# A graph network kernel on one core: x2's load ahead of chunk 1's adjacency, x2's sums turned in 32x32 blocks by VectorE, and a last chunk in halves

### What is the reference?

```python
def attention(h, adj, W, a):              # 4 heads of 32 features
    hp = (h @ W).reshape(n, H, FH)
    s = einsum('nhf,hf->hn', hp, a[:, :FH]); d = einsum('nhf,hf->hn', hp, a[:, FH:])
    e = leaky_relu(s[:, :, None] + d[:, None, :], 0.2)
    e = where(adj > 0, e, -inf)
    return elu(einsum('hij,jhf->ihf', softmax(e, axis=2), hp).reshape(n, H * FH))

def conv(x, a, eps, W, b):                # 3 layers of 128 x 128
    ax = a @ x
    h = ax + (1.0 + eps[0]) * ax
    for i in range(3):
        h = relu(h @ W[i].T + b[i])
    return h

x = _layernorm(x + attention(x, adj, W, a))
both = concatenate((conv(x, adj, eps1, W1, b1), conv(x2, adj, eps2, W2, b2)), axis=1)
x = _layernorm(x + both @ Wm.T + bm)
```

### Which lines change?

GpSimd waits for all of `x2` before it issues chunk 1's adjacency loads. VectorE turns x2's sums in blocks of 32x32 after it has evacuated a chunk; the store, now 16 transfers of 32 partitions, puts every block in its place, so that what is loaded back is already turned; ScalarE reads it from `x2s` in place of PSUM and `turn_x2_sums` is gone. The layers stand after other groups of the gathers. The last chunk leaves the common loop: its layers for x2 run between the groups of its own gather, and the rest is done in two halves of 256 rows, rectified by ScalarE and VectorE, each half merged, normalised and stored by itself (the second on ScalarE's queue).

```diff
             def store_x2_sums(n):
-                sp.wait_ge(dve_evac, n * K + K)
-                sp.dma_start(x2s_dram[n].rearrange("p (k f) -> p k f", k=K),
-                             sums[:, :, AX:ACC]).then_inc(x2s_stored, 16)
+                sp.wait_ge(x2_blocks, n + 1)
+                for ib in range(NB):
+                    for fb in range(NB):
+                        sp.dma_start(
+                            x2s_dram[n][fb * Q:(fb + 1) * Q, :].rearrange("f (k i) -> f k i", k=K)[
+                                :, :, ib * Q:(ib + 1) * Q],
+                            x2_turned_sums[ib * Q:(ib + 1) * Q, :].rearrange("f (k n) -> f k n", k=K)[
+                                :, :, fb * Q:(fb + 1) * Q]).then_inc(x2s_stored, 16)
 
...
             load_x2_sums(NC - 1, 1)
+            def x2_sums_used(p):
+                sp.wait_ge(hid_ready, p * (2 * L + 2) + 2)
+
             for r in range(2):
-                sp.wait_ge(gin_done, r + 1)
+                x2_sums_used(r)
                 load_x2_sums(r, r)
...
             pool.wait_ge(s_first_sums, 1)
+            pool.wait_ge(x2_landed, 16 * NB)
             load_chunk(1)
...
-            def turn_x2_sums(p, par):
-
-                pe.wait_ge(x2s_landed[par], p * 8 + (16 - 8 * par))
-                for k in range(K):
-                    mm = pe.transpose(ps[:, 2 * par + 1, k * P:(k + 1) * P], x2s[:, par, k, :], ident[:])
-                mm.then_inc(gin_done, 1)
-
...
+            gather(2, 0, gin_masks[2], (ring_landed[0], 16),
+                   dict(zip((0, 1, 2, 3, 5, 6, 7), layers(0) + layers(1)[:L])))
+            gather(3, 1, gin_masks[3], (ring_landed[1], 16),
+                   dict(zip((0, 2, 4, 6, 7), layers(1)[L:] + layers(2))))
+            for p in range(4, NC - 1):
+                gather(p, p % 2, gin_masks[p % 2], (mask_landed[p % 2], (p // 2 - 1) * 16),
+                       dict(zip((1, 3, 5, 7), layers(p - 1))))
+
+            def last_x2_layer(l):
+                pe.wait_ge(last_x2_hid, l + 1)
+                pe.matmul(ps[:, 7, :], wt[:, L + l, :], hid[:, 6 + l % 2, :],
+                          start=True, stop=True).then_inc(last_x2_mlp, 1)
+
+            def last_layer(l):
+                for half in range(2):
+                    pe.wait_ge(last_hid[half], l + 1)
+                    pe.matmul(ps[:, 4 + half, 0:CH // 2], wt[:, l, :], hid[:, 4 + l % 2, last_cols[half]],
+                              start=True, stop=True).then_inc(last_mlp[half], 1)
+
+            def last_merge(half, q):
+                for k in range(K // 2):
+                    mm = pe.matmul(ps[:, half, k * F:(k + 1) * F],
+                                   hid[:, 4 + 2 * q + L % 2, (half * K // 2 + k) * P:(half * K // 2 + k + 1) * P],
+                                   wt[:, 2 * L + q, :], start=(k == 0 and q == 1), stop=(q == 0),
+                                   skip_group_check=True)
+                return mm
+
+            rest = layers(NC - 2)
+            between = [rest[0], None, rest[1], lambda: last_x2_layer(0), rest[2], rest[3],
+                       lambda: last_x2_layer(1), lambda: last_x2_layer(2)]
+            wait_apart(pe, [(mask_landed[1], ((NC - 1) // 2 - 1) * 16),
+                            (hid_ready, (NC - 1) * (2 * L + 2) + (2 - 2 * (2 * L + 2)))])
+            for c in range(NC):
+                mm = add_neighbours(c, 1, gin_masks[1])
+                if c == NC - 1:
+                    mm.then_inc(last_gathered, 1)
+                if c != 1:
+                    between[c]()
+            last_layer(0)
+            pe.wait_ge(last_x2_hid, L + 1)
+            for half in range(2):
+                last_merge(half, 1)
+            last_layer(1)
+            last_layer(2)
+            for half in range(2):
+                pe.wait_ge(last_hid[half], L + 1)
+                last_merge(half, 0).then_inc(last_merged[half], 1)
...
+                    if q == 1:
+                        act.wait_ge(x2s_landed[par], n * 8 + (16 - 8 * par))
+                    act.activation(hid[:, 2 * q, :],
+                                   ps[:, 2 * par, :] if q == 0 else x2s[:, par].rearrange("p k f -> p (k f)"),
+                                   ACT.Copy, scale=gain[:, q:q + 1]).then_inc(hid_ready, 1)
                 for l in range(L):
                     for q in range(2):
...
+            layer(0)
+            act.wait_ge(x2s_landed[1], 16 * (NC // 2))
+            act.activation(hid[:, 6, :], x2s[:, 1].rearrange("p k f -> p (k f)"), ACT.Copy,
+                           scale=gain[:, 1:2]).then_inc(last_x2_hid, 1)
+            layer(1)
+            last_x2_layer(0)
+            layer(2)
+            act.wait_ge(o_var, NC - 1)
+            act.activation(std[:, 0:K], moments[:, :, 1], ACT.Sqrt, bias=ln_eps[:, 0:1]).then_inc(o_std, 1)
+            last_x2_layer(1)
+            last_x2_layer(2)
+            act.wait_ge(last_gathered, 1)
+            for half in range(2):
+                act.activation(hid[:, 4, last_cols[half]], ps[:, 2, last_cols[half]], ACT.Copy,
+                               scale=gain[:, 0:1]).then_inc(last_hid[half], 1)
+            for l in range(L):
+                act.wait_ge(last_mlp[0], l + 1)
+                act.activation(hid[:, 4 + (l + 1) % 2, last_cols[0]], ps[:, 4, 0:CH // 2], ACT.Relu,
+                               bias=bias[:, l:l + 1]).then_inc(last_hid[0], 1)
+            for half in range(2):
+                act.wait_ge(last_var[half], 1)
+                act.activation(std[:, last_k[half]], moments[:, last_k[half], 1], ACT.Sqrt,
+                               bias=ln_eps[:, 0:1]).then_inc(last_std[half], 1)
+            act.wait_ge(last_o_ready[1], 1)
+            for b in range(NB):
+                act.dma_start(out_v[last_c, b][:, K // 2 * F:K * F],
+                              res[b * Q:(b + 1) * Q, 2, last_k[1], :].rearrange("p k f -> p (k f)")
+                              ).then_inc(last_stored, 16)
...
+                wait(dve, x2s_stored, n * 256)
+                dve.wait_ge(dve_evac, n * K + K)
+                dve.transpose(x2_turned_sums[:].rearrange("p (k n) -> p k n", k=K),
+                              sums[:, :, AX:ACC]).then_inc(x2_blocks, 1)
...
+            for l in range(L):
+                dve.wait_ge(last_mlp[1], l + 1)
+                dve.tensor_scalar(hid[:, 4 + (l + 1) % 2, last_cols[1]], ps[:, 5, 0:CH // 2],
+                                  bias[:, l:l + 1], 0.0, ALU.add, ALU.max).then_inc(last_hid[1], 1)
+            cen, o = res[:, 0], res[:, 2]
+            dve.wait_ge(o_ready, NC - 1)
+            for half in range(2):
+                ks = last_k[half]
+                dve.wait_ge(last_merged[half], 1)
+                link(dve.tensor_tensor(cen[:, ks, :], ps[:, half, 0:K // 2 * F].rearrange(
+                    "p (k f) -> p k f", f=F), xs[:, last_c * K + ks.start:last_c * K + ks.stop, :], ALU.add))
+                for k in range(ks.start, ks.stop):
+                    last = dve.bn_stats(stats[:, k, :], cen[:, k, :])
+                link(last)
+                for k in range(ks.start, ks.stop):
+                    last = dve.bn_aggr(moments[:, k, :], stats[:, k, :])
+                last.then_inc(last_var[half], 1)
+            dve.wait_ge(out_stored, (NC - 1) * 16 * NB)
+            for half in range(2):
+                ks = last_k[half]
+                dve.wait_ge(last_std[half], 1)
+                link(dve.reciprocal(rstd[:, ks], std[:, ks]))
+                for k in range(ks.start, ks.stop):
+                    last = dve.tensor_scalar(o[:, k, :], cen[:, k, :], moments[:, k, 0:1], rstd[:, k:k + 1],
+                                             ALU.subtract, ALU.mult)
+                last.then_inc(last_o_ready[half], 1)
```

More of the change, by code:

```diff
@@ L113, in gat_gin_resnorm_kernel @@
         rstd = sb("rstd", [P, NT], F32)
+        x2_turned_sums = sb("x2_turned_sums", [P, K * F], F32)
         third_part = sb("third_part", [P, GROUP * H * G], F32)
@@ L176, in gat_gin_resnorm_kernel @@
         mask_stored = [sem(f"mask_stored{r}") for r in range(2)]
+        x2_blocks = sem("x2_blocks")
         x2s_stored = sem("x2s_stored")
         x2s_landed = [sem(f"x2s_landed{r}") for r in range(2)]
-        ring_landed = sem("ring_landed")
+        ring_landed = [sem(f"ring_landed{r}") for r in range(2)]
         mask_landed = [sem(f"mask_landed{r}") for r in range(2)]
@@ L244, in gat_gin_resnorm_kernel @@
         o_ready = sem("o_ready")
+        last_x2_hid = sem("last_x2_hid")
+        last_x2_mlp = sem("last_x2_mlp")
+        last_gathered = sem("last_gathered")
+        last_hid = [sem(f"last_hid{half}") for half in range(2)]
+        last_mlp = [sem(f"last_mlp{half}") for half in range(2)]
+        last_merged = [sem(f"last_merged{half}") for half in range(2)]
+        last_var = [sem(f"last_var{half}") for half in range(2)]
+        last_std = [sem(f"last_std{half}") for half in range(2)]
```

(83 more changed lines are left out.)

### What does the profiler show before the change?

How to read it: one execution, slowest core, us unless ns; L and a number is a source line. 1 busy time by engine, 2 the same in 40 slices (tenths; PEclk the granted TensorE clock), 3 DMA queues, 4 the chain that set the end, 5 groups by cost and what they waited for, 6 DMA issues and landing times.

```text
span 726.5 us, 17008 instructions
## 1 busy us (share of the span) xinstructions
PE 673.9 (93%) x7153; PEld 554.3 (76%) x7153; DVE 527.1 (73%) x876; ACT 523.6 (72%) x742; POOL 225.2 (31%) x237
## 2 busy tenths in 40 slices
PE   4444999999999999999999999999999999999985
PEld 4344998998999999999999999999974544455442
DVE  3898989999999999899899799898974020111112
ACT  2797999999989989998999999898522232322312
POOL 4500504558535519408435053251320000000000
PEclk9867999999999999999999999999999999999998
DMA  8999599509609807904921000000042113444001
GB/s 175 105 178 228 49 156 164 57 16 218 75 2 216 90 2 198 109 2 163 113 32 60 2 17 2 2 31 1 2 157 105 30 40 120 145 144 145 12 4 29
DMA packets 33062, 61.67 MB, mean 85 GB/s; under 512 B 4576, under 2 KB 26464, under 8 KB 30560
## 3 DMA queue, kind: packets, MB, share of 16 engines
q0 software_dynamic: 18432, 16.79, 24.9%
q1 hardware_dynamic: 14560, 43.85, 17.9%
HBM read 94.11 MB, written 16.84 MB: 153 GB/s over the span
## 4 chain that ended last, share of the span: by engine, by line
PE 73%; ACT 14%; DMA 6%; issue 3%; DVE 2%; POOL 1%; SPq 0%; DVEq 0%; ACTq 0%
PE ps L604 26%; PE ps L614 23%; PE ps L649 16%; ACT ring L719 13%; PE ps L631 6%; DMA mask<-in_L_gnn_x_dram 3%; DMA mask<-in_adj_dram 2%; PE ps L639 2%; POOL mask L459 1%; DMA xs<-in_x_dram 1%; PE ps L657 0%; ACT parts L726 0%; DVE stats L1168 0%; DVE parts L937 0%; DVE ring L1035 0%
## 5 line engine op out<-in xcount | busy, mean ns | idle before, releaser
L719 ACT ACTIVATE ring<-s_all,dbig 128x512 fp8e4<-128x512 f32 x589 | 431.1, 855 | 24.4 <-PE ps L604 24.4
L604 PE MATMUL ps<-parts,ring 128*128 128x132 f16 x4096 | 415.9, 223 | 29.5 <-DVE ring L1035 28.0
L614 PE MATMUL ps<-parts,maskT 128*128 128x260 f16 (+1 forms) x2048 | 387.7, 271 | 0.0
L604 PEld LDWEIGHTS ps<-parts,ring 128*128 128x128 fp8e4 x4096 | 324.2, 98 | 55.5 <-issue 30.4
L1053 DVE TENSOR_SCALAR ring<-s_all,dneg 128x512 uint8<-128x512 f32 x435 | 227.9, 618 | 18.3 <-PE ps L604 18.2
L614 PEld LDWEIGHTS ps<-parts,maskT 128*128 128x128 fp8e4 x2048 | 162.5, 98 | 0.0
L1035 DVE TENSOR_TENSOR ring<-ring,maskT 128x2048 int32<-128x2048 int32 x64 | 150.9, 2359 | 2.5 <-ACT ring L719 2.5
L1164 DVE TENSOR_TENSOR sums<-ps,xs 128x512 f32<-128x512 f32 x8 | 5.5, 692 | 134.8 <-PE ps L639 134.8
L459 POOL DMA_DIRECT2D mask<-in_adj_dram x128 | 78.4, 632 | 44.2 <-ACT uw L767 17.6
L649 PE MATMUL ps<-maskT,mask 128*128 128x512 fp8e4 x384 | 89.7, 387 | 0.0
L837 ACT ACTIVATE s_all<-ps,bias 128x512 f32<-128x512 f32 x48 | 33.0, 687 | 62.4 <-PE ps L631 62.4
(11 more groups left out here) (112 smaller groups left out, 350.3 us busy)
## 6 DMA issues: line engine op xcount, KB each, us to landing
mask<-in_adj_dram POOLq DMA_DIRECT2D x128, 128.0 KB, 13.5
mask_words<-maskT SPq DMA_DIRECT2D x6, 2048.0 KB, 7.9
maskT<-mask_words SPq DMA_DIRECT2D x4, 2048.0 KB, 9.5
s_all<-s_rows SPq DMA_DIRECT2D x7, 1024.0 KB, 9.4
ring<-mask_words SPq DMA_DIRECT2D x2, 2048.0 KB, 11.0
xs<-in_x_dram SPq DMA_DIRECT2D x8, 256.0 KB, 7.1
mask<-in_L_gnn_x_dram SPq DMA_DIRECT2D x4, 512.0 KB, 13.6
x_sums<-sums SPq DMA_DIRECT2D x8, 256.0 KB, 9.7
```

The lines of the kernel that those rows point to most:

```text
L604: mm = pe.matmul(ps[:, bank, at:at + HB], ringf8[:, c % RING, h, cols, k], head_parts[:, c * K + k, h], start=(c == 0 and k == 0 and (h == ...
L614: mm = pe.matmul(ps[:, 2 * t + 1, HB:HB + width], maskTf8[:, par, c, cols, k], z_x2_part[:, c * K + k, r, 0:width], start=False, stop=done ...
L719: return act.activation(ringf8[:, c % RING, h, :, k], s_all[:, par, h, :], ACT.Relu, bias=dbig[:, c * K + k, h:h + 1], scale=STEP_GAIN, sa ...
```

### How long did it take before?

| what | value |
|---|---|
| median of 3 runs (lowest to highest) | 726.85 us (726.8 to 728.07) |
| profiled execution, its own time | 728.49 us |
| its span in the profile | 726.5 us |
| busy over the span: TensorE, VectorE, ScalarE, GpSimd | 673.9, 527.1, 523.6, 225.2 us |
| TensorE and VectorE busy in 60 to 140 us | 70.29 and 77.01 of 80 us, granted clock 0.94 |
| TensorE and VectorE busy in 300 to 520 us | 220.00 and 203.19 of 220 us, granted clock 1.00 |
| TensorE and VectorE busy in 600 to 640 us | 40.00 and 3.43 of 40 us, granted clock 1.00 |
| TensorE and VectorE busy in 712 to 727 us | 5.96 and 3.23 of 15 us, granted clock 0.84 |
| one 32x32-block transpose of 128x1024 words on VectorE (L906) | 1.229 us, 32 times |
| the 64 issues of adjacency loads up to 140 us | 10.5 to 116.3 us, landing after 3.9 to 28.6 us (median 12.9) |

### What was expected?

TensorE was taken as the limit, with almost no other idle time after its chunk 0 wait until the second stage. Gains of 4.8 + 3.1 + 5.0 = 12.9 us gave 714.0 us, 8 times in 10 between 708.0 and 720.5.

### Did it help?

Change in run time: -1.6%.

| what | before | after |
|---|---|---|
| median time | 727.19 us (4 runs, 726.8 to 728.07) | 715.66 us (4 runs, 715.38 to 716.45) |
| ratio, with its 95% interval | | 0.9842 (0.9824 to 0.9859) |
| profiled execution: time, span | 728.49 us, 726.5 us | 716.45 us, 714.6 us |

The kernel became 11.5 us faster. The forecast was 714.0 us, 12.9 us less, between 708.0 and 720.5.

A forecast was written before the change was run, and what follows sets the result against it.

The forecast's parts named there:

- x2 ahead of the adjacency: In chunk 0, x2 lands before VectorE asks for it, giving back nearly all of a 5.00 us wait: 4.8 us.
- The transposes of x2's sums: Between gathers in the second stage, seven TensorE transposes of 0.44 us leave: 3.1 us gained.
- VectorE's block transposes: VectorE's turning of x2's sums, estimated 0.6 us each, falls in idle time in every chunk: counted as nothing.
- The end of the kernel: From the last transposes to the end, 21.3 us become an estimated 16.3 us: 5.0 us gained.
- The slow clock after TensorE's pause: In chunk 0, a shorter TensorE wait may spare the slow clock: possibly 2 us more, outside the sum.
- The way to a slower time: Chunk 1's adjacency, issued some 19 us later, stalls TensorE 15 us or more: about 730 us; chance of slower 0.05.

### Why was the prediction right, and which of its terms were not?

**The whole.** The forecast was 12.9 us less and the measured difference 11.5 us, 727.19 to 715.66 us. The main cause of the gain is that TensorE waits less in three places, and the largest is x2's transfer: with x2 loaded ahead of chunk 1's adjacency and nothing else changed, the kernel took 724.5 us beside 728.66 us, 4.2 us less. This figure is the weaker one, since three of the ten runs of the kernel before were at 726.3 us and would make it 1.8 us. Taking the new last chunk out of the changed kernel cost 3.5 us in the last stage of the trace (4.2 us in the medians of two occasions, 719.84 us); taking x2's early load out of what was left cost another 4.1 us (723.9 us), on one occasion, and the two kernels' runs lie apart (719.6 to 720.75 and 722.98 to 725.01 us). In the traces of the two kernels the time from ScalarE's copy of the first scores to the first gather is 5.0 us shorter, from the first to the last gather 4.5 us and from the last gather to the end 3.3 us; the copy itself came 1.0 us later.

**x2 ahead of the adjacency, forecast 4.8 us.** The mechanism was right. Before, VectorE waited 5.00 us for x2, ScalarE 4.77 us for the scale made from it, and TensorE 9.45 us for the ring; x2's four transfers, issued at 37.6 to 38.9 us, took up to 19.0 us while chunk 1's adjacency moved too. Without that adjacency they took up to 11.0 us and were there when GpSimd, which now waits for them, issued it at 50.54 us, 2.4 us before VectorE asked. The 5.0 us from that copy to the first gather were gained almost wholly, 4.8 us, before ScalarE's first pass over x2 (44.34 to 39.51 us); from the start of this pass to the first gather it is 465.9 us before and 465.7 us after. What the forecast did not see is who takes over: ScalarE reaches this pass without a wait, 39.5 us after its copy in each of six kernels. Before, the moment was set by the transfer, so a late start of the program was in part hidden behind it: in the kernel with VectorE's turning but without x2's early load, a copy 1.4 us later (27.70 against 26.28 us) gave a pass only 0.6 us later (71.24 against 70.62 us). Now it counts in full. In the profiled pair the copy came 1.0 us later and the first gather 4.0 us earlier (532.49 against 536.52 us).

**The transposes of x2's sums, forecast 3.1 us between the first and the last gather; 4.5 us measured** (147.46 to 142.92 us). The seven transposes of 0.44 us went as forecast. The rest is a wait that the forecast did not read in the profile: in the gather of chunk 2 TensorE stood 1.38 us for ScalarE, which took chunk 0's square root ahead of the input of chunk 1's layers (the input came 3.2 us after the merge, one group covers 1.8 us). The change leaves one group without work there, and the wait was covered. With the layers put back after the old groups, it was there again (1.4 us) and the stage took 144.56 us.

**VectorE's block transposes, counted as nothing.** Right: each took 0.71 us (forecast 0.6), and a kernel without them and without the 128 small transfers took 715.6 us, the same as with them (715.66 us), with the same stages; the part of its result that comes from x2 is another.

**The end of the kernel, forecast 5.0 us, measured 3.3 us** (42.52 to 39.19 us from the start of the last gather). This is the term that was mis-sized. The forecast priced the stretch behind the gather well: 14.6 us estimated without the two layers that moved into the gather, and 14.4 us from the end of the last group of the gather at 700.24 us. It took the last gather itself as a sum of durations, 1.7 us longer by two layers; it became 3.4 us longer (21.4 to 24.8 us), with a new wait of 1.48 us in it: a layer follows the first group, and it can start only 3.3 us after the merge, since ScalarE first takes the square root, for which VectorE's sums are ready after 2.3 us; one group covers 1.8 us. With the layer one group later, the stage took 37.51 us, 5.0 us less than before, and the kernel 713.57 us.

A part of what the new end gained is the clock, which the forecast does not name. Before, TensorE waited 2.81 us ahead of the last layers, and soon after they began its granted clock was 0.5 for 3.4 us (709.4 to 712.9 us); of the layers' matmuls some two ran in a microsecond there and four at the clock of 1.00 behind it. With the last chunk in halves the longest wait of TensorE behind the gather was 1.14 us, and the granted clock read 1.00 until its last matmul. All four kernels with the old end show these 3.4 us, none of the four with the new one does. By these counts they are worth about 1.7 us, an estimate. How much of the rest comes from the halves and how much from x2's layers in the gather no run separates.

**The slow clock after TensorE's pause.** The forecast left room for 2 us here, and nothing came of it. The pause in chunk 0 shrank from 9.45 to 5.02 us, and the stretch at the lower of the two levels of the granted clock (0.5, 1.2 GHz, against 1.00, 2.4 GHz) from 10.2 us (64.3 to 74.6 us) to 6.8 us (63.2 to 70.0 us). But most of what went lay inside the pause: TensorE worked through 5.5 us of the stretch before and 6.0 us after, and the first four matmuls behind the pause took 0.60 us in both. Nor did a shorter stretch help: in four other kernels with x2 ahead it was 3.4 us, and they took 505.3 to 505.4 us from the copy to the first gather, as the changed kernel did (505.25 us).

**The way to a slower time** was chunk 1's adjacency coming too late. GpSimd issued it from 50.5 us and not from 26.6 us, 24 us later where the forecast said 19; the issues from there to 80 us landed after 8.0 to 23.9 us, and none of VectorE's four turnings from 77.67 us on waited for it.

### What carries over to other kernels?

When two loads share the DMA engines, the one that is asked for first should have them alone: here one added wait on another load, with no byte moved less, gave 4.1 to 4.2 us in the medians. Then look for the engine that takes over, since it bounds the gain, and here it made the kernel sensitive to a late start that had been hidden in part.

When work is put between groups of matmuls, count for each piece not its duration but the time from its last input to its start, through all that the in-between engine does first. A square root placed ahead of a copy made a distance of one group too short and two groups enough, twice in this kernel, and one slot was worth 1.6 to 1.7 us each time.

### What was not expected of the hardware?

The start of the program varies by up to 1.9 us between the profiled executions of eight kernels that have the same instructions there. ScalarE's copy of the first scores began between 25.82 and 27.72 us. The sixteen float32 passes of the first projection took 2.02 us in the kernel before and 3.21 us in the one with the turning alone; timelines of TensorE in the two:

```profile
13.48 2.02 PE L542 MATMUL ps<-wext,mask 128*128 128x136 f32 x16
```

```profile
13.72 3.21 PE L569 MATMUL ps<-wext,mask 128*128 128x136 f32 x16
```

The granted clock in the records reads 1.00 from 9 us on in both, so it does not tell these apart. The Trainium skill, in TensorE: Matmul & The Clock Gate, Part 1, says that the number of slow matmuls at a kernel's start differs from run to run; the durations agree with it, and that it was the clock is not shown here. Differences of less than about 2 us were therefore read from the stages and not from medians alone. The start does not explain all of the spread: the kernel before itself gave 725.31 to 729.37 us in two groups, and its only trace, of a run in the upper group, has an early copy (26.28 us).

Transfers in pieces of 128 bytes cost this kernel no time, since nothing waited for them: packets under 512 bytes rose from 4,576 to 22,944, the share of the hardware queue from 17.9 to 19.9%, and the time without them was the same. The Trainium skill, in DMA: Bandwidth & Descriptors, section Specifications, gives 512 bytes as the least size for full rate. No run here measured the rate of such pieces; the small transfers landed 3.3 us after their issue at the median.
